# The FFN's quantized token groups reach the next tile's operand by a transposing transfer on the sync queue in place of eight TensorE transposes and a ScalarE copy

## The chip, the cores and the metric

The kernel runs on one Trainium2 chip, on 8 cores. Each core works on one batch element of its own and talks to no other core. Time is the device time of the slowest core, in microseconds (us); less is better.

## The reference

Each of the 8 batch elements has 4096 tokens of 1024 values. Two residual layers follow each other:

```python
x = x + layernorm(attn(layernorm(x), W_in, W_sel_in, W_sel_out, W_out, d_param))   # a gated linear recurrence
x = x + layernorm(ffn(layernorm(x), w1, conv_w, conv_b, w2))

def act_quant(x):                       # one scale per token
    scale = 127.0 / jnp.clip(jnp.max(jnp.abs(x), axis=-1, keepdims=True), 1e-05)
    return jnp.clip(jnp.round(x * scale), -128, 127) / scale

def ffn(x, w1, conv_w, conv_b, w2):     # widths 1024 -> 4096 -> 1024
    h = bit_linear(x, w1)               # einsum of act_quant(x) with ternary w1
    h = silu(depthwise_conv1d(h, conv_w, conv_b))    # 3 taps along the tokens
    return bit_linear(h, w2)            # einsum of act_quant(h) with ternary w2
```

The change concerns the input of the first product of the FFN: act_quant(layernorm(x)), one row per token, must lie with the 1024 features on the partitions before TensorE can contract over them.

## The kernel before, in words

Every engine's instruction stream is written out by hand. A small class `Q` collects instructions for each engine in the order of the calls, and puts semaphore waits in front of them; a wait that an engine has already made is left out. The functions `V`, `A`, `G`, `P` add to VectorE (DVE), ScalarE (ACT), GpSimd (POOL) and TensorE (PE). `q.dma("sy", ...)` adds a transfer to the queue of the sync engine (SP), which waits for each transfer's semaphores in order. So the order of the calls is the order on the chip.

The program has two stages. The first (loop over `H`) does the recurrent layer in 32 groups of 128 tokens, stores its result `x2c` to HBM, and quantizes the weights `w1q` and `w2q` into SBUF along the way. It also quantizes and transposes the first four groups of the FFN's input, on TensorE with `quant_T` and ScalarE with `quant_Tev`, into `xqT0`.

The second stage is the FFN: 8 tiles (f) of 512 tokens, each with 32 hidden chunks of 128. One loop over n = 32 f + chunk issues a step:

- `w1_mm(n)`: 8 matmuls of 128x512 into one of two halves of `pO` (L717). Their moving operand is `xqT[f % 2]`, and the first one of a tile waits for `a_t2` of the tile's last group.
- `evac(n)` (L723) copies `pO` to `hp` on ScalarE, `tap1` (L740) and `conv0`, `conv2`, `conv1` (L747, L754, L759) do the three taps, `silu` (L766) the activation, `minmax` (L774) keeps the running extremes.
- `w2_mm(m)` with m = n - 38: 8 matmuls of 128x512 into `pF` (L844), after `quant_mul` and `quant_rnd` (L827, L833) have quantized that piece of `h` with the tile's scales. At a tile's start `absmax_comb` (L783), `absmax_T` (L791, TensorE), `scales`, `bcast` (L811, TensorE) make these scales.
- every 8 steps one group of 128 tokens, gq = 4 + n // 8, is prepared for the next tile: `ln3_center` at n % 8 = 0, `ln3_sq` and `ln3_max` (L415, L411) at 1, `ln3_chain` at 2, `ln3_fin` and `quant_k` (L435) at 3, `quant_x` (L440, VectorE) writes the quantized group to `xqmB` at 4, `quant_T` (L447) puts eight 128x128 transposes on TensorE into the PSUM bank `pT1` at 5, and `quant_Tev` (L452) copies the bank on ScalarE into the group's place in `xqT[gq // 4 % 2]` at 6. So the last group of a tile is written at step 32 f - 4, transposed at 32 f - 3, and the tile begins at step 32 f. `xqmB` is a single buffer: `quant_x` of a group waits for `p_t2` of the group before it.
- n from 0 to 223 has such groups (28 of them, 4 to 31). The second product joins at n = 38, and runs on for 38 steps behind the first.

On the sync queue, `load_x2q(gq + 2)` at n % 8 = 4 fetches the group after next and waits for `quant_x`; `fin_store` and `load_x2` at n % 8 = 1 store a finished output group and fetch the residual of a later one.

Of the kernel before, what the change touches and what calls it, by code (L numbers as in the profile page):

```python
# [14 lines left out]
D = 1024  # L15
# [14 lines left out]
class Q:  # L30
# [35 lines left out]
        self.q[en].append(emit)  # L66
        return (sem, self.cnt[sem]) if inc else None

    def dma(self, en, out, in_, sem, *toks):
        self.wait(en, *toks, (sem, self.cnt.get(sem, 0)))  # L70
        self.cnt[sem] = self.cnt.get(sem, 0) + 16
        self.q[en].append(lambda e, S: e.dma_start(out=out, in_=in_).then_inc(S[sem], 16))  # L72
        return (sem, self.cnt[sem])

    def all(self):
# [3 lines left out]
def build_program():  # L79
# [15 lines left out]
    q = Q()  # L95
# [6 lines left out]
    def sb(name, cols, dt):  # L102
        at = place[0]
        place[0] = at + (cols * size[dt] + 31) // 32 * 32
        return nc.alloc_sbuf_tensor_at(name, [128, cols], dt, offset=at)
# [52 lines left out]
    xqT = [xqT0, sb("xqT1", 4096, BF16)]  # L158
# [8 lines left out]
    xqmB = sb("xqmB", D, BF16)  # L167
# [10 lines left out]
    with st_:  # L178
# [5 lines left out]
        pT1b = pT1.ap().bitcast(BF16).rearrange("p (k t) -> p k t", k=8)  # L184
# [30 lines left out]
        t = G(lambda e: e.memset(ones[:, :], 1.0))  # L215
# [15 lines left out]
        v_mx, a_sq, g_r3, v_a1, a_k, v_xq, p_t2, a_t2 = Z(), Z(), Z(), Z(), Z(), Z(), Z(), Z()  # L231
        pT0_free, pT1_free = [None], [None]
# [211 lines left out]
        def quant_T(gi, xqm, bank, free):  # L444
            q.wait("t", v_xq[gi], free[0])
            for c in range(8):
                p_t2[gi] = P(lambda e, c=c: e.transpose(  # L447
                    bank[:, c, :], xqm[:, 128 * c:128 * (c + 1)], identb[:, :]),
                    inc=(c == 7))

        def quant_Tev(gi, dst, bank, free, *toks):
            free[0] = a_t2[gi] = A(lambda e: e.activation(  # L452
                dst.rearrange("p (k t) -> p k t", k=8), bank[:, :, :], AF.Identity),
                p_t2[gi], *toks)


        v_w1q, v_w2q, v_mean, v_part = Z(34), Z(34), {}, []
# [158 lines left out]
        for H in range(NG + 7):  # L616
            gT, go = grp(H - 1), grp(H - 6)

            gc, gs, gk, gq = [first4(grp(H - d)) for d in (7, 8, 9, 10)]
# [67 lines left out]
        for en in ("sy", "v", "a", "g", "t"):  # L687
# [4 lines left out]
        p_w1, a_ev, a_bt, v_ts, v_stt, v_cv, a_si, v_mm = (Z(NW), Z(NW), Z(NW), Z(NW), Z(NW),  # L692
                                                         Z(NW), Z(NW), Z(NW))
# [18 lines left out]
        def w1_mm(n):  # L712
            f, c = n // 32, n % 32
            xT = xqT[f % 2].ap().rearrange("p (g k t) -> p g k t", g=4, k=8)
            q.wait("t", a_t2[4 * f + 3], a_ev[n - 2] if n >= 2 else None)
            for k in range(8):
                p_w1[n] = P(lambda e, k=k: e.matmul(  # L717
                    bankW1[n % 2], w1q[:, HD * k + 128 * c:HD * k + 128 * (c + 1)],
                    xT[:, :, k, :], start=(k == 0), stop=(k == 7)),
                    inc=(k == 7))  # L720
# [5 lines left out]
        def restore(s):  # L726

            f, c, b = s // 8, 4 * (s % 8), 4 * (s % 2)
            g_re[s] = G(lambda e: e.tensor_copy(hp3[:, b:b + 4, 0:2], hs4[:, (f + 1) % 2, c:c + 4, :]),
                        *((v_stt[4 * s - 5], a_bt[4 * s - 5]) if s >= 2 else ()),  # L730
                        g_sv[s - 8] if f else g_z)
# [56 lines left out]
        def absmax_T(f):  # L788
            q.wait("t", v_amax[f], v_sc[f - 1] if f else None)
            for g in range(4):  # L790
                p_am[f] = P(lambda e, g=g: e.transpose(  # L791
                    pT0b[:, g, :], amax[:, 128 * g:128 * (g + 1)], identb[:, :]), inc=(g == 3))
# [14 lines left out]
        def bcast(f):  # L807
            s2 = cols4("sc2", f)
            q.wait("t", v_sc[f], pT1_free[0])
            for g in range(4):  # L810
                p_bc2[f] = P(lambda e, g=g: e.matmul(  # L811
                    pT1[:, 128 * g:128 * (g + 1)], s2[:, g:g + 1].to_broadcast([128, 128]),
                    identf[:, :], start=True, stop=True), inc=(g == 3))
            pT1_free[0] = v_bc2[f] = V(lambda e: e.tensor_copy(bc2[f % 2][:, :], pT1[:, :]),
                         v_q[32 * (f - 2) + 31] if f >= 2 else None, p_bc2[f])
# [20 lines left out]
        def w2_mm(m):  # L836
            f, g, j = m // 32, (m % 32) // 8, m % 8
            Gx = m // 8
            pb = pairW2[Gx % 2]
            q.wait("t", v_q[m], *(v_w2q[4 * j:4 * j + 4] if m < 8 else ()),  # L840
                   a_fa[Gx - 2] if Gx >= 2 and j == 0 else None)
            for c in range(4 * j, 4 * j + 4):
                for jj in range(2):
                    p_w2[m] = P(lambda e, c=c, jj=jj: e.matmul(  # L844
                        pb[:, 512 * jj:512 * (jj + 1)],
                        h43[:, ring(32 * f + c), 128 * g:128 * (g + 1)],
                        w2q[:, D * c + 512 * jj:D * c + 512 * (jj + 1)],
                        start=(c == 0), stop=(c == 31)), inc=(c == 4 * j + 3 and jj == 1))
# [107 lines left out]
        for n in range(NW + 32 + LAG + 8):  # L956
            m = n - 32 - LAG
            f1, s1 = n // 32, n % 32
            if n < NW and n % 4 == 0:
                restore(n // 4)  # L960

            if n < NW:
                w1_mm(n)
            if s1 == 3 and 1 <= f1 <= NF:
                absmax_T(f1 - 1)
            if s1 == 4 and 1 <= f1 <= NF:
                bcast(f1 - 1)
            if 0 <= m < NW:
                w2_mm(m)
            if m == NW:  # L970
                last_mm()

            if 0 <= n - 1 < NW:
                tap1(n - 1)
            if n % 2 == 1 and 0 <= n - 2 < NW:
                silu(n - 2)
            if n < NW:
                evac(n)

            gq, r = 4 + n // 8, n % 8  # L980
            if gq < NG:
                if r == 0:
                    ln3_center(gq, x2q[gq % 2], x2q[gq % 2])
                if r == 1:
                    ln3_sq(gq, x2q[gq % 2], junkB)
                    ln3_max(gq, x2q[gq % 2])
                if r == 2:
                    ln3_chain(gq)
                if r == 3:
                    ln3_fin(gq)  # L990
                    quant_k(gq, x2q[gq % 2])
                if r == 4:
                    quant_x(gq, x2q[gq % 2], xqmB)
                    load_x2q(gq + 2)
                if r == 5:
                    quant_T(gq, xqmB, pT1b, pT1_free)
                if r == 6:
                    quant_Tev(gq, xqT[gq // 4 % 2][:, D * (gq % 4):D * (gq % 4 + 1)], pT1b, pT1_free,
                              p_w1[32 * (gq // 4 - 2) + 31] if gq >= 8 else None)

            cv = n - 1 if 0 <= n - 1 < NW else None
            mq = m + 1 if 0 <= m + 1 < NW else None
            mx = n - 3 if n % 2 == 0 and 0 <= n - 3 < NW else None
            if mq is not None:
                quant_mul(mq)
            if cv is not None:
                conv0(cv)
            if mx is not None:
                minmax(mx, 0)
            if mq is not None:  # L1010
                quant_rnd(mq)
            if cv is not None:
                conv2(cv)
            if mx is not None:
                minmax(mx, 1)
            if cv is not None:
                conv1(cv)
            if s1 == 2 and 1 <= f1 <= NF:
                absmax_comb(f1 - 1)
            if s1 == 3 and 1 <= f1 <= NF:  # L1020
                scales(f1 - 1)
            next(work, None)
            if n == 31:
                q.wait("v", v_w2q[31], *kw_free)
            if n == 0:
                v_x2z[0] = V(lambda e: e.memset(x2r[0][0:1, :], 0.0))
            if n == 32:
                for Gx in range(2):
                    load_x2(Gx)

            if n < NW and n % 4 == 3:
                save(n // 4)

            if m >= 8 and m % 8 == 0 and m // 8 - 1 < NG:
                fin_stats(m // 8 - 1)
                fin_chain(m // 8 - 1)
            if m >= 10 and m % 8 == 2 and (m - 10) // 8 < NG:
                fin_apply((m - 10) // 8)
            if m >= 11 and m % 8 == 3 and (m - 11) // 8 < NG:
                fin_store((m - 11) // 8)  # L1040
                load_x2((m - 11) // 8 + 2)
            if n == NW + 2:
                last_hidden()
# [77 lines left out]
```

## Time and profile before

| | |
|---|---|
| median of 3 runs | 1410.9 us (1337.93, 1410.9, 1515.07) |
| the profiled execution | 1344.48 us |
| its span on the slowest core | 1342.9 us (other cores 1332.0 to 1340.6) |
| PE busy | 1145.5 us, 85% |
| DVE busy | 1116.7 us, 83% |
| ACT busy | 847.1 us, 63% |
| POOL busy | 390.2 us, 29% |

The span is the time from the first to the last instruction of the slowest core; the 1.6 us between it and the execution's own time lie around it. The profile shows one execution, which was near the shortest of the runs shown. The first stage and the preparation of weights take about the first 365 us, the FFN the rest.

### The profile page before, as it was taken

How to read it: one execution, taken by the hardware profiler on the slowest of the kernel's cores; microseconds unless marked ns; L12 is line 12 of the kernel's file. 1: busy time of each engine (PE TensorE's matmuls, PEld its weight loads, DVE VectorE, ACT ScalarE, POOL GpSimd, SP SyncE). 2: the span in 40 equal slices, each digit the busy share in tenths (PEclk: the TensorE clock that was granted, in tenths of full speed). 3: DMA queues.
4: the chain of work that ended last, by engine and by line, in shares of the span. 5: the costliest groups of instructions: out<-in, count | busy, mean ns of one | idle time of the engine just before them, and what ended most of it. 6: DMA issues, size and time to landing. Idle time of an engine off the chain costs nothing.

```text
span 1342.9 us, 18659 instructions; the slowest of 8 cores (1332.0 to 1342.9 us)
## 1 busy us (share of the span) xinstructions
PE 1145.5 (85%) x6167; PEld 593.3 (44%) x6184; DVE 1116.7 (83%) x2326; ACT 847.1 (63%) x1123; POOL 390.2 (29%) x638
## 2 busy tenths in 40 slices
PE   0378778773267799999999999999999999999897
PEld 0256666662122344444444444444444444444442
DVE  0269998987499999999999999999999999888761
ACT  0798999885497766666666666666665666555101
POOL 1114223221162113323234322343322342212233
PEclk9988999996599999999999999999999999999899
DMA  9996689986830101211111211111211101100120
GB/s 194 317 327 214 202 254 290 321 266 189 265 110 32 53 26 47 79 47 63 48 47 48 79 48 63 48 48 48 79 58 53 48 32 52 44 32 32 50 77 32
DMA packets 40099, 146.51 MB, mean 109 GB/s; under 512 B 4804, under 2 KB 4804, under 8 KB 39748
## 3 DMA queue, kind: packets, MB, share of 16 engines
q1 hardware_dynamic: 39572, 142.69, 33.1%
q0 software_dynamic: 432, 2.62, 1.2%
q8 instruction: 51, 0.84, 0.3%
q14 instruction: 44, 0.36, 0.1%
HBM read 114.36 MB, written 33.55 MB: 110 GB/s over the span
## 4 chain that ended last, share of the span: by engine, by line
PE 64%; DVE 12%; DMA 11%; ACT 7%; issue 3%; SPq 2%; POOL 0%; POOLq 0%; DVEq 0%; ACTq 0%
PE pF L844 31%; PE pO L717 27%; DMA stg<-w1T 4%; DMA stgC<-w2T 3%; SPq L72 2%; DMA x2c<-xs 2%; DVE h L754 2%; DVE h L759 1%; PE pF L326 1%; ACT junk L550 1%; DVE h L747 1%; PE pF L947 1%; ACT xn L278 1%; DMA xs<-x 1%; DVE accP L774 1%
## 5 line engine op out<-in xcount | busy, mean ns | idle before, releaser
L717 PE MATMUL pO<-xqT,w1q 128*128 128x512 bf16 x2048 | 487.6, 382 | 48.5 <-ACT hp L723 24.3
L844 PE MATMUL pF<-w2q,h 128*128 128x512 fp8e4 x2048 | 479.9, 380 | 1.8 <-DVE h L833 1.8
L717 PEld LDWEIGHTS pO<-xqT,w1q 128*128 128x128 fp8e4 x2048 | 198.6, 98 | 292.5 <-issue 65.8
L844 PEld LDWEIGHTS pF<-w2q,h 128*128 128x128 bf16 x2048 | 200.2, 98 | 241.8 <-issue 4.6
L723 ACT ACTIVATE hp<-pO 128x512 bf16<-128x512 f32 x256 | 152.0, 594 | 228.0 <-PE pO L717 226.4
L754 DVE SCALAR_TENSOR_TENSOR h<-hp,cwt,h 128x512 bf16<-128x512 bf16 x256 | 197.1, 770 | 0.7
L740 ACT ACTIVATE bt<-hp,cwt 128x512 bf16<-128x512 bf16 x256 | 184.0, 719 | 6.6
L766 ACT ACTIVATE h<-h 128x1024 bf16<-128x1024 bf16 x128 | 134.9, 1054 | 82.0 <-DVE h L759 81.8
L827 DVE TENSOR_TENSOR h<-h,bc 128x512 bf16<-128x512 bf16 x256 | 151.1, 590 | 0.0
L759 DVE TENSOR_TENSOR h<-h,bt 128x512 bf16<-128x512 bf16 x256 | 115.9, 453 | 14.4 <-ACT bt L740 1.3
L890 POOL TENSOR_SCALAR sm<-sm 128x1 f32<-128x1 f32 (+1 forms) x33 | 17.2, 522 | 376.3 <-DVE sm L877 376.3
L747 DVE TENSOR_SCALAR h<-hp,cwt,cbt 128x512 bf16<-128x512 bf16 x256 | 107.8, 421 | 14.9 <-ACT hp L723 14.5
L774 DVE TENSOR_TENSOR accN<-accN,h 128x1024 bf16<-128x1024 bf16 x120 | 94.7, 789 | 0.0
L905 POOL TENSOR_TENSOR yev<-yev,x2r 128x1024 f32<-128x1024 f32 (+1 forms) x33 | 78.1, 2368 | 45.4 <-ACT yev L901 45.4
L372 PE MATMUL pO<-woutT_b,ysb 128*128 128x512 bf16 x111 | 33.8, 426 | 67.2 <-DVE xs L393 38.2
L901 ACT ACTIVATE yev<-pF,sm 128x1024 f32<-128x1024 f32 (+1 forms) x33 | 39.6, 1199 | 78.2 <-POOL sm L895 78.2
L774 DVE TENSOR_TENSOR accP<-accP,h 128x1024 bf16<-128x1024 bf16 x120 | 82.2, 685 | 0.1
L735 POOL COPY hs<-hp 128x8 bf16<-128x8 bf16 x64 | 24.1, 377 | 191.0 <-ACT hp L723 191.0
L833 DVE TENSOR_SCALAR h<-h 128x512 bf16<-128x512 bf16 x256 | 73.7, 288 | 1.2
L326 PE MATMUL pF<-selh,wsoT_b 128*128 128x256 bf16 x512 | 71.5, 308 | 3.3 <-ACT selh L319 3.3
L285 PE MATMUL pT<-identb,xn 128*128 128x128 bf16 x256 | 23.9, 248 | 54.8 <-ACT xn L278 53.5
L550 ACT ACTIVATE junk<-stg 128x1024 bf16<-128x1024 f32 x54 | 56.7, 1050 | 11.0 <-DMA stg<-w1T 9.4
(146 smaller groups left out, 1401.4 us busy)
## 6 DMA issues: line engine op xcount, KB each, us to landing
stg<-w1T SPq DMA_DIRECT2D x40, 512.0 KB, 17.1
xs<-x SPq DMA_DIRECT2D x32, 512.0 KB, 12.4
stg<-w2T SPq DMA_DIRECT2D x32, 512.0 KB, 9.1
x2c<-xs SPq DMA_DIRECT2D x32, 512.0 KB, 9.6
stgC<-w2T SPq DMA_DIRECT2D x32, 512.0 KB, 7.9
x2r<-x2c SPq DMA_DIRECT2D x31, 512.0 KB, 4.2
out<-yev SPq DMA_DIRECT2D x31, 512.0 KB, 2.9
x2q<-x2c SPq DMA_DIRECT2D x28, 512.0 KB, 3.3
```

Of the source, the lines that this page charges most:

```text
L326: t = P(lambda e, gi_=gi_, m=m, k=k: e.matmul(pF[:, at + 256 * gi_:at + 256 * (gi_ + 1)], wsoT[:, 1024 * k + 128 * m:1024 * k + 128 * (m + ...
L717: p_w1[n] = P(lambda e, k=k: e.matmul(bankW1[n % 2], w1q[:, HD * k + 128 * c:HD * k + 128 * (c + 1)], xT[:, :, k, :], start=(k == 0), stop ...
L723: a_ev[n] = A(lambda e: e.activation(hp3[:, n % 8, 2:514], bankW1[n % 2], AF.Identity), *((v_stt[n - 8], a_bt[n - 8], g_sv[n // 4 - 2]) if ...
L740: a_bt[n] = A(lambda e: e.activation(bt[n % 3][:, :], hp3[:, n % 8, 1:513], AF.Identity, scale=cwt[:, 3 * c + 1:3 * c + 2]), v_cv[n - 3] i ...
L747: v_ts[n] = V(lambda e: e.tensor_scalar(H_, hp3[:, n % 8, 0:512], cwt[:, 3 * c:3 * c + 1], cbt[:, c:c + 1], OP.mult, OP.add), p_w2[32 * (o ...
L754: v_stt[n] = V(lambda e: e.scalar_tensor_tensor(H_, hp3[:, n % 8, 2:514], cwt[:, 3 * c + 2:3 * c + 3], H_, OP.mult, OP.add), v_ts[n])
L759: v_cv[n] = V(lambda e: e.tensor_tensor(H_, H_, bt[n % 3][:, :], OP.add), v_stt[n], a_bt[n])
L766: a_si[n] = a_si[n - 1] = A(lambda e: e.activation(pair(n), pair(n), AF.Silu), v_cv[n])
L774: t = V(lambda e: e.tensor_tensor(acc[:, :], acc[:, :], pair(n), o), mm_tok[which], a_si[n])
L827: q_tok[m] = V(lambda e: e.tensor_tensor(piece(m), piece(m), bc2[f % 2][:, 128 * g:128 * (g + 1)].unsqueeze(1).to_broadcast([128, 4, 128]) ...
L844: p_w2[m] = P(lambda e, c=c, jj=jj: e.matmul(pb[:, 512 * jj:512 * (jj + 1)], h43[:, ring(32 * f + c), 128 * g:128 * (g + 1)], w2q[:, D * c ...
L905: g_fo[Gx] = G(lambda e: e.tensor_tensor(Y[0:np_, :], Y[0:np_, :], X2[0:np_, 0:D], OP.add), x2_ld[Gx], a_fa[Gx])
```

## The change

`Q.dma` gets an argument that makes a transfer a transposing one. In the FFN loop the calls of `quant_T` (step n % 8 = 5) and `quant_Tev` (step 6) are gone; `turn_x` stands at step 5 and issues one transfer from `xqmB` to the same place in `xqT`. Its token takes the place of both the transposes' (which `quant_x` of the next group waits for) and the copy's (which `w1_mm` waits for at a tile's start). The first four groups, in the first stage, stay as they were.

```diff
-    def dma(self, en, out, in_, sem, *toks):
+    def dma(self, en, out, in_, sem, *toks, turn=False):
         self.wait(en, *toks, (sem, self.cnt.get(sem, 0)))
         self.cnt[sem] = self.cnt.get(sem, 0) + 16
-        self.q[en].append(lambda e, S: e.dma_start(out=out, in_=in_).then_inc(S[sem], 16))
+        kind = {"transpose": True} if turn else {}
+        self.q[en].append(lambda e, S: e.dma_start(out=out, in_=in_, **kind).then_inc(S[sem], 16))
         return (sem, self.cnt[sem])
...
+        def turn_x(gi, dst, xqm, *toks):
+
+            p_t2[gi] = a_t2[gi] = q.dma("sy", dst.rearrange("p (k t) -> p k t", k=8), xqm[:, :],
+                                        "tx", v_xq[gi], *toks, turn=True)
...
                 if r == 5:
-                    quant_T(gq, xqmB, pT1b, pT1_free)
-                if r == 6:
-                    quant_Tev(gq, xqT[gq // 4 % 2][:, D * (gq % 4):D * (gq % 4 + 1)], pT1b, pT1_free,
-                              p_w1[32 * (gq // 4 - 2) + 31] if gq >= 8 else None)
+                    turn_x(gq, xqT[gq // 4 % 2][:, D * (gq % 4):D * (gq % 4 + 1)], xqmB,
+                           p_w1[32 * (gq // 4 - 2) + 31] if gq >= 8 else None)
```

On TensorE, at the end of the second tile (n = 61 to 64), the order before was (`xqT_112` and `xqT_56` are the two operand buffers):

```order
L844 MATMUL pF<-w2q,h_111 128x512 x7
L447 MATMUL pT<-identb,xqmB 128x128 x8
L717 MATMUL pO<-xqT_112,w1q 128x512 [waits ac]
L717 MATMUL pO<-xqT_112,w1q 128x512 x7
L844 MATMUL pF<-w2q,h_111 128x512 [waits dv]
...
L717 MATMUL pO<-xqT_56,w1q 128x512 [waits ac]
```

And with the change, where the lines of the two products are L723 and L850:

```order
L850 MATMUL pF<-w2q,h_111 128x512 x7
L723 MATMUL pO<-xqT_112,w1q 128x512 [waits ac]
L723 MATMUL pO<-xqT_112,w1q 128x512 x7
L850 MATMUL pF<-w2q,h_111 128x512 [waits dv]
...
L723 MATMUL pO<-xqT_56,w1q 128x512 [waits tx,ac]
```

The eight transposes are gone from between the products, and the first matmul of the tile now waits for the transfers' semaphore `tx` as well.

On the sync queue, in the second tile, the order before was:

```order
L72 DMA x2q_123<-x2c 128x1024 [waits dv,xq0]
L72 DMA out<-yev_130 128x1024 [waits gp]
L72 DMA x2r_132<-x2c 128x1024 [waits x2l1]
L72 DMA x2q_124<-x2c 128x1024 [waits dv,xq1]
```

And with the change:

```order
L73 DMA x2q_123<-x2c 128x1024 [waits dv,xq0]
L73 DMA_TRANSPOSE xqT_56<-xqmB 128x8x128 [waits tx]
L73 DMA out<-yev_130 128x1024 [waits gp]
L73 DMA x2r_132<-x2c 128x1024 [waits x2l1]
L73 DMA x2q_124<-x2c 128x1024 [waits dv,xq1]
L73 DMA_TRANSPOSE xqT_56<-xqmB 128x8x128 [waits tx]
```

Each transposing transfer stands right behind the load of the group after next, whose wait for VectorE (`dv`) is the same one; the `tx` that it waits for is the transfer of the group before.

## Rows read from the trace of the kernel before

**Rows 1.** The page: engines, tenths busy in 40 slices, chain by engine

```profile
PE 1145.5 (85%) x6167; PEld 593.3 (44%) x6184; DVE 1116.7 (83%) x2326; ACT 847.1 (63%) x1123; POOL 390.2 (29%) x638
PE   0378778773267799999999999999999999999897
DVE  0269998987499999999999999999999999888761
PE 64%; DVE 12%; DMA 11%; ACT 7%; issue 3%; SPq 2%; POOL 0%; POOLq 0%; DVEq 0%; ACTq 0%
```

**Rows 2.** Windows: the length of one tile, and most of the FFN

```profile
core 0: us, PE busy (x) PEld busy (x) DVE busy (x) ACT busy (x) POOL busy (x), PEclk, DMA share, GB/s
592.36:706.81 114.45, 113.83 (x558) 52.89 (x557) 107.25 (x237) 72.91 (x100) 38.00 (x54) 1.00 0.17 56
480.00:1240.00 760.00, 756.93 (x3677) 351.00 (x3676) 706.20 (x1553) 475.76 (x653) 234.77 (x330) 1.00 0.15 51
```

**Rows 3.** The chain in order of time, third tile: start, length, what

```profile
637.88 1.73 PE pF L844 x8
639.61 0.45 PE pT L447 x8
640.06 1.73 PE pO L717 x8
641.78 1.73 PE pF L844 x8
```

**Rows 4.** The chain by line, 368 to 462 us (first tile)

```profile
by line: DVE h L754 24.5%; DVE h L759 13.4%; DVE h L747 12.9%; issue 12.3%; DVE accP L774 8.9%; DVE sm L411 4.9%; ACT x2q L435 4.8%; ACT h L766 4.4%; DVE xqmB L440 3.2%; ACT hp L723 3.2%; ACT w2q L540 2.2%; ACT bt L740 1.3%; DVE accP L783 1
```

**Rows 5.** Groups by line, 480 to 1240 us: busy, mean ns, idle before

```profile
L452 ACT ACTIVATE xqT<-pT 128x1024 bf16<-128x1024 bf16 x23 | 23.4, 1018 | 0.0
L440 DVE TENSOR_SCALAR xqmB<-x2q,sm 128x1024 bf16<-128x1024 f32 x23 | 17.3, 751 | 4.6 <-ACT x2q L435 4.1
L447 PE MATMUL pT<-identb,xqmB 128*128 128x128 bf16 x184 | 14.0, 220 | 0.0
```

**Rows 6.** Timeline, all engines, end of the second tile (n = 60 to 64)

```profile
546.43 0.75 DVE L440 TENSOR_SCALAR xqmB<-x2q,sm 128x1024 bf16<-128x1024 f32 x1 [0.30 <-ACT x2q L435]
547.32 0.32 SPq L72 DMA_DIRECT2D x2q<-x2c  x1
553.11 0.61 PE L447 MATMUL pT<-identb,xqmB 128*128 128x128 bf16 x8
555.98 1.02 ACT L452 ACTIVATE xqT<-pT 128x1024 bf16<-128x1024 bf16 x1
560.46 1.89 PE L717 MATMUL pO<-xqT,w1q 128*128 128x512 bf16 x8
```

**Rows 7.** Timelines of DVE, PE and ACT, end of the first tile

```profile
442.48 0.75 DVE L440 TENSOR_SCALAR xqmB<-x2q,sm 128x1024 bf16<-128x1024 f32 x1 [0.50 <-ACT x2q L435]
449.63 1.89 PE L717 MATMUL pO<-xqT,w1q 128*128 128x512 bf16 x8 [0.26 <-ACT xqT L452]
452.22 0.57 ACT L723 ACTIVATE hp<-pO 128x512 bf16<-128x512 f32 x1
456.10 0.40 DVE L747 TENSOR_SCALAR h<-hp,cwt,cbt 128x512 bf16<-128x512 bf16 x1
```

**Rows 8.** DMA issues, 500 to 1100 us: KB each, median us to landing

```profile
x2r<-x2c SPq DMA_DIRECT2D x21, 512.0 KB, 4.1
x2q<-x2c SPq DMA_DIRECT2D x20, 512.0 KB, 3.3
out<-yev SPq DMA_DIRECT2D x20, 512.0 KB, 2.9
```

**Rows 9.** DMA issues, the whole span: the slowest kind to land

```profile
stgQ<-w1T SPq DMA_DIRECT2D x7, 512.0 KB, 21.3
```

**Rows 10.** Waits of the sync queue, 480 to 1240 us: total, times, longest

```profile
SPq L49 <- POOL yev L905: 518.9, 26, 27.8
SPq L49 <- DVE xqmB L440: 199.1, 21, 22.5
```

**Rows 11.** Waits of the engines, 480 to 1240 us

```profile
DVE h L747 <- ACT hp L723: 14.2, 27, 1.3
DVE sm L411 <- POOL x2q L406: 11.0, 10, 1.1
PE pT L791 <- DVE sm L428: 3.0, 5, 0.6
```

## The prediction, made before the change was run

> **What bounds the kernel now.** I read the page's first lines first: PE is busy for 85% of the span and DVE for 83%, and the chain that ended last is PE for 64% [rows 1]. Two engines that close call for a look stage by stage. The slices show that PE is in its nines without a break from about 35% of the span, while the first stage and the first tile are not PE's [rows 1]. The windows make that exact: from 480 to 1240 us PE is busy for 756.93 of 760 us, at a granted clock of 1.00, and one tile of 114.45 us holds 113.83 us of PE, 107.25 us of DVE and 72.91 us of ACT [rows 2]. So in tiles 2 to 8 PE is the bound, DVE has 7.2 us to spare in a tile, and ACT a third. In order of time the chain there is nothing but the two products in turn, 1.73 us each, and once in every 8 steps 0.45 us of transposes between them [rows 3]. The transposes lie on the path. In the first tile they don't: there the second product hasn't begun, and the chain is made of DVE's taps with pieces of ACT; no transpose is in it [rows 4].
>
> **What is removed.** 28 groups lose eight transposes each. The chain charges such an eight with 0.45 us (the matmuls' own 220 ns overlap, so eight of them are not 1.76 us) [rows 3, 5]. Groups 8 to 31 are transposed at n = 37 to 221, while PE is the bound: 24 x 0.45 = 10.8 us come off the path. Groups 4 to 7 belong to the first tile, where DVE leads: 0 us from them, 1.8 at most. ACT loses a copy of 1.02 us in each group [rows 5]. It has the room already and waits for PE's `pO`, so that is worth 0. In the first tile the chain does pass through ACT, and a copy less might give back up to 1 us a group, so 4 us is the end on that side; I take 0, because the copy itself is not in that chain [rows 4]. The bank `pT1` comes free earlier, but `bcast`, its next user, comes 6 steps after the copy anyway: 0. Removed in all: 10.8 us, at most 10.8 + 1.8 + 4 = 16.6.
>
> Does DVE take the saving? With four groups' transposes gone a tile is 114.45 - 1.8 = 112.6 us, and DVE needs 107.25 of it, 95% in place of 94% [rows 2]. DVE's own waits in the 760 us (14.2 us for `hp`, 11.0 us for POOL's centering) are of the kind that shrinks when PE comes sooner [rows 11]. PE waited for DVE at `absmax_T` 5 times, 3.0 us in all [rows 11]. DVE has caught up with ACT some steps before each of these, so that wait neither grows nor goes by the change. I take the whole 10.8 us.
>
> **What is added: one transfer for each group, and one wait.** The transposing transfer is on no row. What the time depends on is its landing L, counted from the end of `quant_x` on DVE to the semaphore, because two things wait for it.
>
> First, PE at a tile's start. At the end of the second tile `xqmB` is ready at 546.43 + 0.75 = 547.18 and the tile's first matmul begins at 560.46: 13.3 us, of which the transposes themselves took 0.45 [rows 6]. So 12.8 us are free, and the same holds at the starts of tiles 4 to 8, since each is the same 4 steps of PE: six starts in all. The first boundary (n = 32) is tighter, since steps are shorter without the second product: `xqmB` at 442.48 + 0.75 = 443.23, matmul at 449.63, where PE was already held for 0.26 us by the copy [rows 7]. That is 6.4 us. But this stage is DVE's: the evacuation of that step ends at 452.22 + 0.57 = 452.79, and DVE takes it up at 456.10, 3.3 us later [rows 7]. So 9.7 us are free there.
>
> Second, `quant_x` of the next group, which waits for `xqmB` to be read: 8 steps of 3.45 us and 0.45, or 28 us, later. Only L above some 27 us touches this; then VectorE stands, with all its taps behind it.
>
> On the sync queue itself nothing of weight is passed. It stands in waits for 518.9 + 199.1 = 718 of 760 us [rows 10]. The transfer's wait on `quant_x` is the one that the load ahead of it makes anyway, and an issue takes 0.32 us [rows 6]. Behind it comes the store of an output group 5 steps later. In the first tile a few weight loads stand behind the transfer, and they wait for POOL, not for the queue. If that cover were gone, the price would be the issue time alone, which no row shows for this kind.
>
> The size of L, by the nearest rows. The group is 256 KB. The fastest 512 KB transfer of this stage lands in 2.9 us, the load right ahead of it on the same queue in 3.3 us [rows 8]. The slowest 512 KB transfers of the whole kernel, among the weight loads with the DMA engines nearly full, take 21.3 us [rows 9]. The bounds are 2.9 and 21.3 us. Here the engines are 15% busy [rows 2], so the value is near the lower rows: the issue of the load (0.3), its landing (3.3), and as much again for the transfer although it has half the bytes, gives L = 7 us, under 12.8 and under 9.7. Cost 0. What my choice leaves out is that transposing may be slower than copying; up to 9.7 us it would cost nothing.
>
> Two statements of the Trainium skill pull apart here. "VectorE: DVE Perf Modes", The three transpose paths, has 1309 ns for one 128x128 block of bf16 through the DMA crossbar against 390 ns on TensorE, and its table of rules says to use TensorE where PSUM will do. Eight blocks one after the other would be an estimated 10.5 us, which behind the load makes L about 14 us and the time about 1346 us. "DMA: Bandwidth & Descriptors", Latency and other measured facts, has 261 GB/s as the effective bandwidth of a transposing transfer, an estimated 1.0 us for the group, by which L stays near 5 us and the time near 1334 us. The trace shows neither; it does show that the 390 ns are not what TensorE pays here (0.45 us for eight in the chain, [rows 3]).
>
> **The sum.** 1344.48 - 10.8 + 0 = 1333.7, say **1334 us**. That is against the profiled execution. The runs shown spread from 1337.93 to 1515.07 with nothing in this profile to explain the spread; the profiled execution is 66 us under their median and 6.5 us over the fastest, so the sum is to be set against undisturbed executions, and against the median of 1410.9 it would be no forecast at all.
>
> **Rivals.**
> (a) *Late landing* (slower). The wait at `w1_mm` takes the place of the transposes. Price: 6 (L - 12.8) + (L - 9.7), as PE has nothing else to do at a tile's start. With L = 21.3 that is 51.0 + 11.6 = 62.6 us, and the time 1344.5 - 10.8 + 62.6 = 1396 us. It eats the saving at L = 13.9 us, and makes the kernel over 2% slower (27 us) from 7 L - 86.5 - 10.8 = 27, L = 17.8 us. For it: the transfer's kind is on no row, and the load goes ahead of it. Against: 15% busy engines and rows of 2.9 to 4.1 us [rows 2, 8]. Chance 0.13, most of it above 17.8.
> (b) *Block by block* (slower). The group goes as eight blocks that each pay a landing of their own. With the smallest landing of a row, 2.9 us [rows 8], L = 23.2 us; the price is 6 x 10.4 + 13.5 = 75.9 us and the time 1410 us; with a third of that for a block L is 7.7 us and nothing is lost. The skill's 1309 ns lies between, as worked out above. Chance 0.08.
> (c) *DVE takes over* (no change). If the stretch between tiles is set by DVE, the 0.45 us reappear as a wait for L833 or at `absmax_T`: 1344.5 us. For it: 94% busy. Against: 7.2 us to spare in a tile where 1.8 are needed [rows 2]. Chance 0.10.
> (d) *Not the transfer that it says*. Should it move single 2-byte elements, a group would be 131,072 pieces, L would pass 28 us and every group would hold DVE: each us above 28 costs some 24 us in all, so the time would be many hundreds of us over any value here. Nothing in this trace speaks for or against. Chance 0.04.
> The forecast keeps 0.65.
>
> **How the numbers follow.** The range goes down to 1344.5 - 16.6 = 1328 and a few us more for the spread between cores and executions (1332.0 to 1342.9 us between cores): 1322. Up, it takes in (c) and (a) to its upper bound, 1396, rounded to 1400; (b) at its dear end and (d) stay out, with the top of (a) less than 0.2 together. A measurement here tells about 2% (27 us) from no change. Faster by over that needs twice what the transposes hold on the path: 0.03. Slower by over 2%: (a) above 17.8 us 0.10, (b) at its dear end 0.06, (d) 0.04, and some for a cost not thought of: 0.22. Within 2%: 0.75.
>
> **What the changed profile would show.** L447 only on `xqmA`, L452 gone from the FFN; in the chain the two products with nothing between them; a tile in 112.6 us in place of 114.4; no wait of PE for the transfer at the starts of tiles; a landing in the row of DMA issues under 9.7 us. The prediction is wrong if PE's idle time before the first matmul of tiles (L723 in the new lines) is over 1 us, if the transfer's issue keeps the sync queue busy for several us, or if PE's wait at `absmax_T` has grown by what was saved.

## The result and the profile after

The changed kernel takes 1329.12 us (median of 4 runs, 1328.15 to 1331.09). Its ratio to the kernel before is 0.9941, 95% interval 0.9917 to 0.9965, and in a second, closer measurement 0.9929, 0.9916 to 0.9941 (1329.32 against 1338.07 us). So the change saves 0.7%, 9.5 us with 7.9 to 11.2 as the interval. The comparison leaves out executions in a slower state of the chip, which both kernels have and which lift the median of 1410.9 that stood ahead. The others of before take 1336.6 and 1337.9 us here and 1336.7 to 1340.0 in the second measurement; its profiled execution takes 1344.5.

The page after, first and second part, answers to [rows 1]:

```profile
PE 1131.8 (85%) x5960; PEld 578.4 (44%) x5960; DVE 1097.6 (83%) x2326; ACT 826.0 (62%) x1095; POOL 396.9 (30%) x638
PE   0377778874267799999999999999999999999897
DMA packets 69665, 153.82 MB, mean 116 GB/s; under 512 B 34372, under 2 KB 34372, under 8 KB 69316
```

The third line was, before:

```profile
DMA packets 40099, 146.51 MB, mean 109 GB/s; under 512 B 4804, under 2 KB 4804, under 8 KB 39748
```

TensorE still sets the pace: PE is in its nines from the same slice on. What is new is in the packets. Packets under 512 B were 4804 before and are 34372: 29568 more for 28 groups, 1056 each, and 7.31 MB more in all, 0.26 MB each. A group goes as about a thousand pieces of 256 B, not as 131,072 of 2 B.

The chain in order of time at the start of the third tile, after, answers to [rows 3]. The tile's first product starts at 554.56; the last two lines are the step of 558.01 again, one and two tiles later:

```profile
552.83 1.73 PE pF L850 x8
554.56 1.73 PE pO L723 x8
556.28 1.73 PE pF L850 x8
558.01 1.74 PE pO L723 x8
...
670.64 1.74 PE pO L723 x8
783.27 1.74 PE pO L723 x8
```

The two products follow each other with nothing between, and 670.64 - 558.01 = 112.63 us is the length of a tile; the window over one tile before is in [rows 2]. The same window after, by its columns us, then busy of PE, PEld, DVE, ACT and POOL, clock, DMA share and GB/s:

```profile
558.01:670.64 112.63, 112.02 (x526) 51.14 (x524) 104.13 (x237) 69.84 (x98) 38.72 (x52) 1.00 0.22 66
```

The timeline at the end of the second tile, after, answers to [rows 6]:

```profile
540.81 0.75 DVE L441 TENSOR_SCALAR xqmB<-x2q,sm 128x1024 bf16<-128x1024 f32 x1 [0.32 <-ACT x2q L436]
...
541.70 0.32 SPq L73 DMA_DIRECT2D x2q<-x2c  x1
...
542.11 1.24 SPq L73 DMA_TRANSPOSE xqT<-xqmB  x1
...
554.39 1.89 PE L723 MATMUL pO<-xqT,w1q 128*128 128x512 bf16 x8
```

The groups of DMA issues after, 480 to 1090 us (median us to landing), which answer to [rows 8], and the extremes over the transposing transfers of the tile view (minimum, median and maximum of the issue in ns, and of the landing):

```profile
x2q<-x2c SPq DMA_DIRECT2D x21, 512.0 KB, 3.7
x2r<-x2c SPq DMA_DIRECT2D x21, 512.0 KB, 4.1
out<-yev SPq DMA_DIRECT2D x20, 512.0 KB, 2.9
...
xqT<-xqmB SPq DMA_TRANSPOSE x22, 4.3
```

```profile
L73 SPq DMA_TRANSPOSE xqT<-xqmB x28: 1237/1237/10800, 373.4 to 1104.9; - x28
...
DMA to landing us min/median/max: 3.1/4.3/15.8
```

`xqmB` is ready at 541.56, the transfer is issued at 542.11 and lands a median 4.3 us later: L is 4.9 us. The sync queue pays 1.24 us for the issue against 0.32 us for a plain one. One issue of the 28 took 10.8 us, and its transfer 15.8 us to land:

```profile
515.34 10.80 SPq L73 DMA_TRANSPOSE xqT<-xqmB  x1
```

This is one of the prediction's signs of being wrong, an issue that keeps the sync queue busy for several us. It stands behind the store of 127 rows that was issued at 505.28, and is taken up again below. It isn't the last group of a tile, so no product waited for it.

To say where the time went, the span is cut at three marks on TensorE: the first matmul of the FFN's first product, the first of the second product, the last of the first product. The numbers are medians over the 8 cores of one profiled execution each, in us; in the third column the cores agree within 0.1.

| kernel | to the first matmul of the FFN | first tile, to the second product | between the marks (steady part) | rest of the second product |
|---|---|---|---|---|
| before | 359.1 | 108.3 | 771.2 | 76.8 |
| after | 353.9 | 108.6 | 760.9 | 77.3 |
| the change again | 353.7 | 108.7 | 760.9 | 77.4 |

The steady part holds 23 of the 24 groups (group 8 comes just ahead of it), and 23 x 0.45 = 10.35 us was to come off: it lost 10.3. The first column differs by 5 us between two executions in a stage that the change doesn't touch.

### The profile page after: what moved, and what is told of

The parts are those of the page before. It is cut to its first block, busy times and chain, and to the rows that moved or that the text cites. A ratio compares the mean times of both kernels' runs of the same rounds, so it can differ in the third digit from the quotient of the medians.

```text
span 1327.8 us, 18272 instructions; the slowest of 8 cores (1319.1 to 1327.8 us)
## 1 busy us (share of the span) xinstructions
PE 1131.8 (85%) x5960; PEld 578.4 (44%) x5960; DVE 1097.6 (83%) x2326; ACT 826.0 (62%) x1095; POOL 396.9 (30%) x638
## 2 busy tenths in 40 slices
DMA packets 69665, 153.82 MB, mean 116 GB/s; under 512 B 34372, under 2 KB 34372, under 8 KB 69316
## 4 chain that ended last, share of the span: by engine, by line
PE 64%; DVE 17%; DMA 7%; ACT 5%; issue 4%; POOL 2%; SPq 1%; POOLq 0%; DVEq 0%; ACTq 0%
PE pF L850 32%; PE pO L723 27%; DMA stg<-w1T 5%; PE pF L327 2%; DVE xs L394 2%; DVE h L760 1%; DVE hsc L357 1%; DMA stgC<-w2T 1%; ACT junk L556 1%; DVE h L765 1%; PE pF L953 1%; DVE accP L780 1%; PE pO L373 1%; DVE ysb L362 1%; DVE h L753 1%
## 5 line engine op out<-in xcount | busy, mean ns | idle before, releaser
L723 PE MATMUL pO<-xqT,w1q 128*128 128x512 bf16 x2048 | 486.4, 381 | 50.2 <-ACT hp L729 26.6
L850 PE MATMUL pF<-w2q,h 128*128 128x512 fp8e4 x2048 | 479.8, 380 | 2.2 <-DVE h L839 2.2
L723 PEld LDWEIGHTS pO<-xqT,w1q 128*128 128x128 fp8e4 x2048 | 199.5, 98 | 301.2 <-issue 68.7
L850 PEld LDWEIGHTS pF<-w2q,h 128*128 128x128 bf16 x2048 | 200.3, 98 | 242.1 <-issue 5.0
L833 DVE TENSOR_TENSOR h<-h,bc 128x512 bf16<-128x512 bf16 x256 | 142.9, 558 | 0.0
L373 PE MATMUL pO<-woutT_b,ysb 128*128 128x512 bf16 x128 | 37.0, 416 | 62.8 <-DVE xs L394 58.7
L741 POOL COPY hs<-hp 128x8 bf16<-128x8 bf16 x64 | 29.3, 458 | 193.4 <-ACT hp L729 193.4
L780 DVE TENSOR_TENSOR accN<-accN,h 128x1024 bf16<-128x1024 bf16 x120 | 85.2, 710 | 0.0
L556 ACT ACTIVATE junk<-stg 128x1024 bf16<-128x1024 f32 x54 | 56.6, 1049 | 10.8 <-DMA stg<-w1T 9.0
```

Source lines behind the costliest of these rows:

```text
L723: p_w1[n] = P(lambda e, k=k: e.matmul(bankW1[n % 2], w1q[:, HD * k + 128 * c:HD * k + 128 * (c + 1)], xT[:, :, k, :], start=(k == 0), stop ...
L780: t = V(lambda e: e.tensor_tensor(acc[:, :], acc[:, :], pair(n), o), mm_tok[which], a_si[n])
L833: q_tok[m] = V(lambda e: e.tensor_tensor(piece(m), piece(m), bc2[f % 2][:, 128 * g:128 * (g + 1)].unsqueeze(1).to_broadcast([128, 4, 128]) ...
L850: p_w2[m] = P(lambda e, c=c, jj=jj: e.matmul(pb[:, 512 * jj:512 * (jj + 1)], h43[:, ring(32 * f + c), 128 * g:128 * (g + 1)], w2q[:, D * c ...
```

## The experiments

**Four kernels that part the change.** The first is the change itself once more.

> The change itself once more, timed closely. Theory A (the saving is 24 eights of transposes at 0.45 us, 10.8 us, and the transfer costs nothing): 0.8% less than before, ratio 0.992, with 771 us between the first matmul of the second product and the last of the first product becoming 761 us on every core. Rival B (the first tile or the first stage gives 2 to 3 us back through the longer sync queue): ratio 0.994 to 0.995, with the distance from the first matmul of the FFN to the first of the second product 2 to 3 us longer than before's 108.3 us.

Measured: 1329.32 us, ratio 0.9929 (0.9916 to 0.9941), 760.9 between the marks, first tile 108.7. A stands for the steady part. B's place isn't there: 0.3 to 0.4 us in the first tile, not 2 to 3.

The second leaves the transfers out from the third tile on, 20 of the 28 groups; the fourth tile and those behind it multiply the operands of the second and third again:

```diff
                 if r == 5:
-                    turn_x(...)
+                    if gq < 12:
+                        turn_x(...)
+                    else:
+                        p_t2[gq] = a_t2[gq] = v_xq[gq]
```

> As the change, but only groups 4 to 11 are transferred; from the third tile on the tiles multiply the operands of the first ones again, so this part of the FFN's input is left out (the groups are still quantized). Theory A (the transfer is free): the same time as the change within 0.1%, 761 us between the marks. Rival B (the transfers slow something, through the DMA engines' share or the writes to SBUF): 1 us or more shorter between the marks.

Measured: 1328.29 us, ratio 0.9927 (0.9913 to 0.9940), 760.9 between the marks. Transfers or none, the steady part is the same to a tenth of a microsecond. There the transfer is free, its 1056 small packets a group included.

The third keeps TensorE's transposes, the fourth ScalarE's copy:

```diff
                 if r == 5:
                     turn_x(...)
+                    d_t = p_t2[gq]
+                    quant_T(gq, xqmB, pT1b, pT1_free)      # third kernel; quant_x waits for it too
+                    p_pe[gq], p_t2[gq] = p_t2[gq], d_t
+                if r == 6:                                  # fourth kernel
+                    pT0_free[0] = a_junk[0] = A(lambda e: e.activation(junkB..., pT0b[:, :, :], AF.Identity), ...)
```

> As the change, but TensorE still makes the eight transposes of each FFN group into the PSUM bank, which nothing reads; only the copy of ScalarE is gone. Theory A (all of the saving is TensorE's): 10.8 us slower than the change, as long as before within 0.1%, 771 us between the marks. Rival C (ScalarE's copy delayed the taps and held part of it): 1 to 4 us less than before.

> As the change, but ScalarE still copies a PSUM bank of the same shape once a group, into a buffer that nothing reads; only TensorE's transposes are gone. Theory A: the same time as the change within 0.1%, 761 us between the marks. Rival C: 1 to 4 us slower than the change.

Measured: with the transposes kept 1339.62 us, ratio 1.0009 (1.0000 to 1.0019), 771.2 between the marks, which is before's number to a tenth. With the copy kept 1327.13 us, ratio 0.9919 (0.9905 to 0.9932), 760.9. All of the saving is the eight transposes on TensorE. The copy was worth nothing; its engine is 63% busy and mostly waits for TensorE.

**Starting the transfer late.** Three kernels put off the start, and so the landing, without changing anything else. The transfer also waits for a product on TensorE:

```diff
-                if r == 5:
-                    turn_x(..., p_w1[32 * (gq // 4 - 2) + 31] if gq >= 8 else None)
+                if r == 6:                      # then 7, then 7 with p_w2[m]
+                    turn_x(..., p_w1[32 * (gq // 4 - 2) + 31] if gq >= 8 else None, p_w1[n])
```

> As the change, but each transfer also waits for the first product of two steps before the tile could begin (step n % 8 = 6), so it starts some 8 us later. It lands 4.3 us after its issue, and 5.2 us are left from there to the tile's first matmul. Theory A (the price of a late landing is only what goes past the tile's start, the threshold is 12.8 us after the quantization): still under it, same time as the change, 761 us between the marks. Rival B (a transfer costs by being near the tile's start, or the copy's slack was smaller than read): some us at each of six starts.

Measured: 1329.79 us, ratio 0.9935 (0.9919 to 0.9952), 760.9 between the marks. At the end of the second tile the group is ready at 541.34 and the transfer is issued at 549.30; a landing of 3.0 us (median) makes L 11.0 us, 6 us more than in the change and still under 12.8. It costs nothing.

> As the last one, one step later (n % 8 = 7): the transfer starts when the last first-product step of the old tile is done, 1.7 us before the new tile's first matmul. Theory A: landing 4.5 us after that, so TensorE stands some 2.8 us at each of the six later starts, 17 us, between the marks 778 us, and up to 3 us more in the first tile: about 1346 us, ratio 1.006. Rival: the lag of the second product covers part of it, under 10 us in all.

Measured: 1337.54 us, ratio 0.9988 (0.9977 to 0.9999), 767.0 between the marks: 6.1 us, where A expected 17. Its timeline at a tile's start, and its waits on TensorE from 480 to 1240 us (total, times, longest):

```profile
550.68 1.23 SPq L73 DMA_TRANSPOSE xqT<-xqmB  x1
...
553.97 1.89 PE L723 MATMUL pO<-xqT,w1q 128*128 128x512 bf16 x8 [1.71 <-DMA xqT<-xqmB]
```

```profile
PE pO L723 <- DMA xqT<-xqmB: 10.2, 6, 1.7
```

Two things made it cheaper. With the load ahead of it long landed the transfer lands in 3.1 us (median), not 4.5, so TensorE waits 1.7 us and not 2.8 at each of six starts. And of the 10.2 us waited, 4.1 come back. 3.0 of these have a row. In the change TensorE waits for VectorE's `absmax_comb` once in each of five tiles, 3 steps after a tile's start (rows of the change again, same window):

```profile
PE pT L797 <- DVE sm L429: 3.0, 5, 0.6
```

In the late kernel this row is gone; most likely VectorE used the pause to catch up. The remaining 1.1 us have no row of their own.

> As the run with the transfer started at step n % 8 = 7, but it waits for the second product of that step, 1.73 us later again. There TensorE waited 1.7 us at each of six starts, and 6.1 us were lost between the marks (767.0 against 760.9). Theory A (what is given back after a stall is a fixed piece for each start, and every us beyond it is lost in full, so the price rises by 6 us for each us of landing): a wait of 3.4 us at each start and 777.4 us between the marks, ratio about 1.007. Rival B (the lag of the second product takes up part of every us): 770 to 774 us.

Measured: 1358.58 us, ratio 1.0159 (1.0138 to 1.0180), 789.3 between the marks, 12 us more than A and far from B. The waits are as A had them (core 3):

```profile
PE pO L723 <- DMA xqT<-xqmB: 20.6, 6, 3.5
```

What neither theory had is the row behind a wait. On the same core, at the start of the fifth tile, with the windows of the first set and of what follows the second (PE, PEld, DVE, ACT and POOL busy, then the granted clock):

```profile
782.36 3.57 PE L723 MATMUL pO<-xqT,w1q 128*128 128x512 bf16 x8 [3.41 <-DMA xqT<-xqmB]
785.73 3.16 PE L850 MATMUL pF<-w2q,h 128*128 128x512 fp8e4 x8
...
782.36:785.73 3.37, 3.37 (x9) 1.17 (x10) 1.00 (x2) 0.00 (x0) 0.00 (x0) 0.50 0.00 0
788.72:795.00 6.28, 6.28 (x31) 2.85 (x30) 5.71 (x9) 3.60 (x7) 3.92 (x3) 1.00 0.49 171
```

A set of eight that takes 1.89 us takes 3.57: behind the pause TensorE's granted clock is 0.50, its lower level of 1.2 GHz, and 1.00, 2.4 GHz, from the end of the second set on. Summed over the six starts of this core the sets behind the wait are 12.3 us over 1.89 each. 20.6 + 12.3 = 32.9 us, less the 28.7 that this core lost between the marks (789.6 against 760.9), leaves 4.2 given back, near the 4.1 of the kernel before. So A's statement on what is given back holds: a fixed piece for a start. Its price of 6 us for each us of landing holds only as long as the pause doesn't bring the clock down: 1.7 us didn't, 3.4 us did at each of the six starts.

**The other queue.** The transfer is issued by ScalarE:

```diff
-            p_t2[gi] = a_t2[gi] = q.dma("sy", dst.rearrange("p (k t) -> p k t", k=8), xqm[:, :],
+            p_t2[gi] = a_t2[gi] = q.dma("a", dst.rearrange("p (k t) -> p k t", k=8), xqm[:, :],
```

> As the change, but the transfer is issued by ScalarE on its own DMA queue, in place of the sync engine. Theory A (anything that keeps TensorE free is worth the same): ScalarE pays the issue, 1.24 us a group, where it paid 1.02 us for the copy, and has 37% idle in these tiles: the same time as the change, 761 us between the marks. Rival B (issuing holds ScalarE until the quantized group is there, and the evacuations of the first product stand behind it): TensorE waits for a bank, 1 us or more a group, 24 us in all.

Measured: 1340.24 us, ratio 1.0017 (0.9984 to 1.0051). Between the marks 760.9, so there A is right and B wrong. But the first tile takes 120.0 us in place of 108.6, which neither theory had. TensorE waits once, at the first start of a tile:

```profile
457.95 9.73 PE L723 MATMUL pO<-xqT,w1q 128*128 128x512 bf16 x32 [13.13 <-DMA xqT<-xqmB]
```

The DMA issues from 436 to 446 us of this kernel, with the median landing last in a row where there is one:

```profile
x2q<-x2c SPq DMA_DIRECT2D x1, 512.0 KB, 3.2
x2r<-x2c SPq DMA_DIRECT2D x1, 512.0 KB, 26.0
x2r<-x2c SPq DMA_DIRECT2D x1, 508.0 KB
xqT<-xqmB ACTq DMA_TRANSPOSE x1, 16.4
```

The last group's transfer took 16.4 us to land. Beside it run the first residual loads, and one of them has 127 rows (508 KB). The GB/s line of before for 438 to 475 us shows what such a load does:

```profile
GB/s 0 0 0 0 0 0 44 244 283 4 22 27 27 27 27 35 27 111 337 151 27 27 27 27 22 27 27 27 27 27 27 22 27 62 328 177 22 0 0 0
```

Some 20 us at 27 GB/s where other slices reach 300; 508 KB at 27 GB/s are 19 us. "DMA: Bandwidth & Descriptors" of the Trainium skill, Why a DMA increments its semaphore by 16 and not by 1, says that a transfer issued by hardware descriptors uses the largest number of engines up to 16 that divides its rows, and one for 127 rows; the trace agrees, since 16 x 27 = 432 GB/s is near 442, the highest slice in the GB/s line of the scalar-queue kernel, 436 to 446 us. The explanation to be tested is that the transposing transfer has pieces on that engine too, and waits for them. On the sync queue it stands ahead of the long load by the order of the calls (439.11 against 440.40 us) and so escapes it. The test makes each transfer of 127 rows two, of 112 and 15 rows:

```diff
+            if p1 - p0 == 127:
+                late_rows[0] = q.dma("sy", x2r[Gx % 2][p1 - 15:p1, 0:D], x2_h[r0 + 112:r0 + 127, :], "x2s", v_x2z[0])
+                p1 -= 15
             x2_ld[Gx] = q.dma("sy", x2r[Gx % 2][p0:p1, 0:D], ...)
```

> The transfers on ScalarE's queue as in the run before, and the one residual load of 127 rows and the one store of 127 rows are each made as two transfers, of 112 and of 15 rows. Theory A (the 127-row load runs on one DMA engine at 26 GB/s for 20 us, and the transfer of the last group before the second tile waits for its share on that engine): the landing of that transfer falls from 16.4 to under 5 us, the first tile's 120.0 us between its marks return to about 108.6, and the time to that of the change, ratio about 0.993. Rival B (issuing from ScalarE is what costs in the first tile, where ScalarE is on the chain): still 115 us or more there.

Measured: 1334.22 us against 1342.04, ratio 0.9945 (0.9931 to 0.9959); first tile 109.9; landing 6.6 at most. The issues in the same place:

```profile
x2r<-x2c SPq DMA_DIRECT2D x1, 512.0 KB, 6.9
x2r<-x2c SPq DMA_DIRECT2D x1, 448.0 KB
x2r<-x2c SPq DMA_DIRECT2D x1, 60.0 KB, 5.3
xqT<-xqmB ACTq DMA_TRANSPOSE x1, 6.6
```

10.1 of the 11.4 us are back, so the transfer of 127 rows is the cause and B is out; that the pieces meet on one engine is still the reading, as no row shows single engines. A's landing under 5 us was missed: 6.6 us still hold TensorE for 3.3 us, most likely because here the transfer runs beside the loads and not ahead of them. The same split on the sync queue, as the likely best version:

> The change with only the 127-row load and store made as two transfers each. Theory A: the landing of 15.8 us that one group of the second tile shows falls to the others' 4.3, and since 12.8 us were free and that group isn't a tile's last, nothing of it was on the path: the same time as the change within 0.1%, ratio 0.993. Rival B (the long transfers held the sync queue and that cost something at the second tile's start): 1 to 3 us less than the change.

Measured: 1333.13 us against 1342.04, ratio 0.9935 (0.9920 to 0.9949), first tile 108.8, 760.9 between the marks, landing 3.0 to 5.4. The longest landing of 15.8 us is gone, and so is the issue of 10.8 us (1.34 at most); the ratio is the change's: A. No version is measurably better than the change itself.

**The same trick where the DMA engines are full.** In the first stage the 32 groups of the recurrent layer's input go the same way:

```diff
-                ln1_T(gT)          # eight transposes on TensorE
...
-                ln1_Tev(gT)        # a copy of 0.64 us on VectorE
...
+                turn_1(gT)         # q.dma("sy", dst, xn[gi % 2][:, :], "t1", a_xn[gi], ..., turn=True)
```

`ln1_chain` also waits for the `ln1_xn` of two groups before, which the copy had ordered until then.

> The change, and the same trick in the first stage: the 32 groups of the recurrent layer's input go to the operand by transposing transfers, in place of eight transposes and a VectorE copy of 0.64 us each. Theory A (what made it free in the FFN is a landing of 4.3 us with the DMA engines 15% busy; here they are over 70% busy, and plain transfers of this queue land in 8 to 22 us): the landing passes the one step or so (9 to 12 us) that is free, and the first stage gets longer, by 10 to 100 us. Rival B (VectorE is the bound of the first stage, 90% busy, and its 20 us come off): 5 to 20 us shorter than the change.

Measured: 1371.29 us, ratio 1.0246 (1.0226 to 1.0267), against 0.993 for the change. The first stage ends at 382.1 in place of 353.9 us, 28 us later. The waits of TensorE from 0 to 380 us, and the landings:

```profile
PE pT L308 <- DMA xinT<-xn: 109.9, 9, 64.5
```

```profile
xinT<-xn SPq DMA_TRANSPOSE x32, 8.0
```

64.5 us of the wait are the start itself, 15.8 us later than the 48.7 us of the change; the other 45 us are eight waits. The landing is 8.0 us (up to 16.2). TensorE's granted clock is lower too, 0.86 in both stretches of 100 to 200 and 200 to 300 us against 0.91 and 0.95 in the change; what share of the 28 us that holds is open. B is out.

> The trick in the first stage as in the run before, but with those 32 transfers issued by ScalarE on its own queue; the FFN's stay on the sync queue. Theory A (the loss of 28 us in the first stage is the place in the sync queue: behind weight loads in the rings, and the loads behind a wait): most of it returns, the first stage ends at 350 to 365 us, total 1325 to 1340 us. Rival B (the DMA engines are full whichever queue asks, and ScalarE, 90% busy there, pays 40 us of issue for nothing that it had before): 375 us or more to the FFN's first matmul, total over 1350 us.

Measured: 1425.58 us, ratio 1.0626 (1.0606 to 1.0646); first stage 437.8 us. Here A failed: leaving the sync queue made it 56 us worse. ScalarE's timeline shows a place where it stands:

```profile
59.17 1.34 ACTq L73 DMA_TRANSPOSE xinT<-xn  x1
60.67 1.06 ACT L563 ACTIVATE junk<-stg 128x1024 bf16<-128x1024 f32 x1 [15.18 <-issue]
```

Every transfer on one semaphore first waits for the one before to land, and the first four took 18.7 us (median) while weights were loading. On the sync queue that wait holds up loads; on ScalarE it holds up an engine that is about 90% busy in this stage of the kernel before (91.7 and 89.8 of 100 us each). B had the engine and the direction; that the wait for the semaphore and not the 1.24 us of issue is the larger part is argued from this row, not tested.

## Why the prediction was right or wrong

**The mechanism was right, and its size.** What bounds the FFN (TensorE from the second tile on), 0.45 us an eight on the path, 24 eights, nothing from the first tile, nothing from ScalarE: the steady part lost 10.3 us for 23 groups, a tile takes 112.63 us where 112.6 was written, and each half of the change alone confirms it (771.2 with the transposes kept, 760.9 with the copy kept). The total, 9.5 us with an interval of 7.9 to 11.2, holds the 10.8.

**The step that failed is the baseline.** "The sum. 1344.48 - 10.8 + 0 = 1333.7" takes one profiled execution as the level of the kernel before. It was 6.5 us over the 1337.9 us of the fastest run beside it, as the prediction itself noted, and the marks say where: 359.1 us to the FFN's first matmul, where ten of the profiled kernels with the same first stage have 352.1 to 356.0 and one 357.8. Why that execution was longer there is open. The level also moves between series: before took 1338.07, 1338.75 and 1338.73 us in three of them and 1342.04 in a fourth, which holds the 356.0 and the 357.8. From 1337.9 the same saving gives 1327; measured were 1329. And against the median of 1410.9 that stood beside it, 1334 reads as a gain of 77 us or 5%, which nobody got: the text said that this was no forecast, but put 1334 forward all the same. The term of its sum that the runs bear out is the difference, 10.8 us or 0.8%; 0.6 to 0.7% was measured. The missing 1 to 2 us lie within the interval. The marks show 0.3 to 0.4 us of them in the first tile and 0.5 to 0.6 behind the last mark, which is no more than these columns differ between cores.

**Landing.** I took L = 7 us between bounds of 2.9 and 21.3; it is 4.9, and 3.1 of landing alone when nothing is ahead. "The issue of the load, its landing, and as much again" was too much by the load's landing, since the two overlap. The first boundary, for which 9.7 us were said to be free, was not in need of it. The 3.3 us that VectorE was to cover there are too many: waits of 3.5, 3.3 and 13.1 us on TensorE (the two late starts, the split and the unsplit scalar queue) made the first tile 1.4 to 1.6, 1.3 and 11.4 us longer, so about 2 us are covered. The bound of 12.8 us at the later starts stands: L = 11.0 cost nothing, and one step of 3.45 us more made TensorE wait 1.7 us.

**The rivals.** (a), late landing, is a true mechanism that didn't occur. Its price, 6 us for each us, was too high near the threshold by 4 us that come back, and too low beyond it, because the formula had no clock in it: for waits of 3.45 us it gives 6 x 3.45 = 20.7 us in the steady part, and 28.7 were measured, 20.6 of waiting and 12.3 of slow clock less 4.2 given back. (b), block by block, is refuted: a group lands in 3.1 us alone, against 8 x 1309 ns = 10.5 us estimated from the Trainium skill's "VectorE: DVE Perf Modes". The estimate of 1.0 us for moving it, from the Trainium skill's "DMA: Bandwidth & Descriptors", fits within a landing of 3.1 us. The advice of the Trainium skill, "VectorE: DVE Perf Modes", Rules for kernel authors, to use TensorE where PSUM will do, was wrong in the FFN, because TensorE was the bound; in the first stage, with the DMA engines nearly full, it held, by 28 us. (c): VectorE had the room, and TensorE's wait for it at `absmax_T` stayed at 3.0 us in 5. The figures of VectorE weren't as read, though: it is busy for 104.13 us of a tile and not 107.25 (1097.6 us in all against 1116.7, and 1116.7 again with the transposes kept), and its wait for POOL's centering, which was to shrink, went from 11.0 to 24.2 us (the change again, the same window). Neither reached the path; why they moved is open. (d): 1056 packets a group.

**The sync queue.** I said that nothing of weight is passed. In the steady part this held for the time, though one issue took 10.8 us behind the store of 127 rows. In the first tile it held by the order of two calls: had the last group's transfer stood behind the 127-row load, it could have cost the whole saving, as it did on ScalarE's queue. No run has that order on the sync queue. The prediction didn't see this load, though its 27 GB/s stand in the trace of before.

**The range and the chances.** 1322 to 1400 holds 1329, but its upper half came from a landing of 21.3 us, taken from the stage with the fullest DMA engines; the rows of the same stage, 2.9 to 4.1, would have allowed 1345. The 0.22 for slower rests on the same landing.

## What to carry to other kernels

When TensorE has no idle time, even 0.45 us of transposes between products is on the path. In this kernel a transposing transfer took it off for nothing, with its data ready some 5 us ahead or more and the DMA engines about 20% busy; with the engines nearly full it cost more than it saved. State a change as a difference or a ratio, and take the level from several runs: one profile's level can be off by as much as the change. Before a transfer gets a deadline, look for transfers whose row count keeps them on one DMA engine, and put it ahead of them.

## What the runs showed of the hardware that had not been expected

- A transposing transfer of 128x1024 bf16 from SBUF to SBUF takes 1.24 us of its queue's issuing engine (plain 512 KB transfers 0.32), moves in about 1056 packets, lands 3.0 to 3.1 us after issue with nothing ahead, 4.3 behind a 512 KB load, and with the engines nearly full 8.0 (up to 16.2) on the sync queue and 8.5 (up to 21.2) on ScalarE's (medians).
- A transfer of 127 rows runs at 27 GB/s for some 20 us and delays transposing transfers behind it on either queue: landings of 15.8 us on the sync queue and 16.4 on ScalarE's, against 5.4 and 6.6 at most when it is split into 112 and 15 rows.
- A pause of 1.7 us left TensorE at 2.4 GHz; pauses of 3.4 us brought it to 1.2 GHz, and the next two sets of eight took up to 3.57 and 3.16 us where 1.89 is usual.
